# Ten graph stages of a GNN and mixture-of-experts kernel: a loop of five turns, or straight code

### What does this kernel compute?

```python
edge_index = jnp.stack([src, dst])                       # 103125 edges, 3125 nodes, 256 wide
xn = _layernorm(x, axis=-1)
x = x + _L0_gnn_ref(xn, edge_index, ...) + _L0_mix_ref(xn[None], ...)[0]
x = x + _L0_ffn_ref(_layernorm(x, axis=-1)[None], ...)[0]
return x

# _L0_gnn_ref
agg = jax.ops.segment_sum(x[src], dst, num_segments=N)
h = jax.nn.relu(agg @ W_rel + b_rel + x @ W_root)        # 512 wide
gates = h @ W_ih.T + b_ih + b_hh
i, f, g, o = jnp.split(gates, 4, axis=-1)
c = jax.nn.sigmoid(i) * jnp.tanh(g)
h_lstm = jax.nn.sigmoid(o) * jnp.tanh(c)
return h_lstm @ W_fc + b_fc

# _L0_mix_ref: linear attention within 8 heads, a fixed 256 x 256 matrix kv applied to each node
# _L0_ffn_ref: layer norm, top 2 of 8 experts, each 256 -> 1024 (gelu) -> 256, weighted sum
```

### Which lines change?

The loop over turns becomes a loop of the program that writes the kernel, so that ten stages stand one behind the other in the instruction stream of each engine. Group numbers, values of waits and addresses in them are constants. The operations, their order, the tiles and the semaphores stay.

```diff
 def each_stage(eng, body):

     body(Stage(0, 0, 0, TPG, TPG, False))
-    with eng.Fori(0, (FULL_GROUPS - 2) // 2) as i:
+    for i in range((FULL_GROUPS - 2) // 2):
         body(Stage(2 * i + 1, i, 1, TPG, TPG, True))
         body(Stage(2 * i + 2, i + 1, 0, TPG, TPG, True))
     g = FULL_GROUPS - 1
```

### Where does the old version spend its time?

One profiled execution on the slowest core, in us unless ns is written; L12 is line 12 of the kernel. 1 busy time (PEld: TensorE's weight loads), 2 busy tenths in 40 slices (PEclk: granted clock), 3 DMA queues, 4 the chain that ended last, 5 costly groups with the idle time before them and its releaser, 6 DMA issues. The chain is left out here.

```text
span 1214.7 us, 25994 instructions
## 1 busy us (share of the span) xinstructions
PE 1033.3 (85%) x8618; PEld 992.4 (82%) x8619; DVE 687.3 (57%) x1803; ACT 525.6 (43%) x1259; POOL 295.1 (24%) x337
## 2 busy tenths in 40 slices
PE   1535899998999999899899999952998999999993
PEld 1325789998998999899899989942998999999993
DVE  6996556656566565666656554123554554645552
ACT  4531344352433435244342532203665666666662
POOL 6100000202011020211102022020537555635622
PEclk9956899999998999999999999555999999999997
DMA  7431000101011010101101011016654664575424
GB/s 244 132 97 49 2 15 13 45 1 44 4 41 41 4 44 1 44 8 37 45 1 44 1 36 27 1 28 223 154 138 106 156 176 99 125 189 134 92 36 131
DMA packets 66443, 85.20 MB, mean 70 GB/s; under 512 B 8416, under 2 KB 57824, under 8 KB 66172
## 3 DMA queue, kind: packets, MB, share of 16 engines
q1 hardware_dynamic: 41004, 52.07, 14.4%
q0 software_dynamic: 25360, 32.00, 12.0%
HBM read 61.36 MB, written 25.83 MB: 72 GB/s over the span
## 5 line engine op out<-in xcount | busy, mean ns | idle before, releaser
L210 PE MATMUL bank<-hTh,w_ihh 128*128 128x250 f32 (+1 forms) x624 | 194.0, 311 | 4.5 <-DVE hTl L1547 4.5
L212 PE MATMUL bank<-hTh,w_ihl 128*128 128x250 f32 (+1 forms) x624 | 180.8, 290 | 0.0
L211 PE MATMUL bank<-hTl,w_ihh 128*128 128x250 f32 (+1 forms) x624 | 180.6, 289 | 0.0
L2021 DVE TENSOR_TENSOR gTl<-bank,gTh 128x256 fp32r<-128x256 f32 x224 | 94.9, 424 | 149.1 <-ACT gTh L1883 142.8
L667 POOL DMA_INDIRECT rows_d<-rows,posu x50 | 64.2, 1285 | 461.7 <-DVE posu L1525 370.8
L875 PE MATMUL bank<-oh_k,oh_a 125*128 125x225 f16 x1050 | 138.8, 269 | 33.4 <-DVE oh_k L1228 33.4
L715 ACT ACTIVATE counts<-bank 128x450 f16<-128x450 f32 x175 | 95.5, 547 | 136.5 <-PE bank L875 130.4
L885 PE MATMUL bank<-counts,xn 128*128 128x250 f16 (+1 forms) x1300 | 151.0, 269 | 2.5 <-issue 2.5
L1228 DVE TENSOR_TENSOR oh_k<-iota_row,k_tab 125x1356 f16<-125x1356 f16 x175 | 150.5, 860 | 0.0
L1877 ACT ACTIVATE bank<-bank,colsT 128x256 f32<-128x256 f32 x224 | 100.1, 447 | 103.3 <-PE bank L212 82.2
L210 PE MATMUL bank<-xTh,w1h 128*128 128x256 f32 x448 | 129.7, 289 | 10.6 <-POOLq L1793 4.3
(11 more groups left out here) (245 smaller groups left out, 2232.1 us busy)
## 6 DMA issues: line engine op xcount, KB each, us to landing
raw_e<-in_L_ffn_W SPq DMA_DIRECT2D x32, 512.0 KB, 7.2
x_blk<-rows_d SPq DMA_DIRECT2D x29, 260.0 KB
w1h<-in_L_ffn_W POOLq DMA_DIRECT2D x7, 1024.0 KB, 10.2
w2h<-in_L_ffn_W POOLq DMA_DIRECT2D x7, 1024.0 KB, 13.2
out<-acc_d SPq DMA_DIRECT2D x1, 3125.0 KB, 12.2
raw<-in_L_gnn_W_ih SPq DMA_DIRECT2D x6, 512.0 KB, 3.6
xn_row<-xn_d SPq DMA_DIRECT2D x12, 250.0 KB
x_row<-in_x SPq DMA_DIRECT2D x12, 250.0 KB
```

The costliest lines, as they stand in the source:

```text
L210: nc.tensor.matmul(out, lh, rh, start=start, stop=False)
L211: nc.tensor.matmul(out, lh, rl, start=False, stop=False)
L212: return nc.tensor.matmul(out, ll, rh, start=False, stop=stop)
L2021: v_.tensor_tensor(gT[1][:, m, :], g32[m % 2][:, 0:SLOTS], gT[0][:, m, :], ALU.subtract).then_inc(gl_ready, 1)
```

### How long did it take before?

| | us |
|---|---|
| median of 3 runs | 1218.37 (1214.88 to 1221.26) |
| the profiled execution | 1216.32, its span 1214.7 |
| PE busy | 1033.3 (85%) |
| DVE busy | 687.3 (57%) |
| ACT busy | 525.6 (43%) |
| POOL busy | 295.1 (24%) |
| granted TensorE clock, mean | 0.929 |

### What happened to the run time?

The kernel now needs 1.1% less time.

| | before | after |
|---|---|---|
| median, us | 1218.07 (1214.88 to 1221.26, 4 runs) | 1204.43 (1203.14 to 1205.32, 4 runs) |
| ratio | | 0.9887, 95% interval 0.9860 to 0.9915 |
| the profiled execution, us | 1216.32, span 1214.7 | 1205.32, span 1203.7 |
| mean granted clock | 0.929 | 0.931 |

A forecast was written before the change was run, and what follows sets the result against it. The prediction took TensorE to bound the kernel in the ten looped stages. From 1218.4 us it took off 7.6 for four jumps and 1 for register arithmetic: about 1210 us, range 1204 to 1217.

The forecast's parts named there:

- The path: Ten looped stages: TensorE bounds them, waiting 7.2 us for the loop at four places and 14.8 us for VectorE's first one-hot tile.
- The sum of the jumps: At four jumps back to the loop head: TensorE's pause before the transposes goes, 4 x 1.90 = 7.6 us.
- Register arithmetic: ScalarE's and VectorE's short handoffs at stage borders: computing wait values and addresses goes, 0.1 us a stage, 1 us in all.
- the dip near 385 us: Fall of the granted clock inside the loop: it may come or go; nothing was counted for it.
- The rival with more code to fetch: Ten straight stages each pay one 1.87 us fetch pause: 11.1 us more, about 1230 us; slower by over 0.5%: chance 0.07.

### Why the direction was right and the size too small

**The main cause.** TensorE stood still for 1.5 to 2.0 us at each of four jumps back to the head of the loop, and behind three of the eight pauses in the two traces of the loop its granted clock stood at half (0.50) over the head of the next stage. A kernel in straight code, without any jump, with only a wait of 1.7 us put in at the same four borders, took 1216.6 us against 1204.4 without the waits and 1218.5 with the loop. So the pause with what follows it is worth about 12 of the 13.6 us that the change gained. (The first and the last time are from one chip; the 1204.4 us were not measured beside them.)

The pause itself reads as the fetch of instructions. The instruction queue q8 had 60 packets wherever TensorE jumped back four times and 52 in the changed kernel, in the one with waits in place of jumps and in the one where only VectorE looped (53 in straight code with registers, whose trace has 25668 instructions against 24629). TensorE went on 1.62 to 1.76 us after such a packet had landed, at 13 jumps of 13.

The prediction was 1210 us and the kernel took 1204.4, a gain of 13.6 us where 8.4 were forecast. That lies at the lower end of the range of 1204 to 1217 us.

**The path was read rightly.** The prediction said that TensorE bounds the ten stages, that it waits for the loop itself at four borders (7.2 us) and that VectorE's first one-hot tile remains as a wait of some 1.5 us. (It counted nine waits for that tile and about 25 us of waits in all; the rows have ten, and its own terms add up to 27. The 0.98 MB of instructions that it gives for the whole run leave out the second queue's 0.16. None of this enters the sum.) After the change the four pauses are gone, and that wait is 1.53 us at each border of stages 2 to 10. With the loop left on TensorE alone the kernel took 1216.7 us, so its jump is the one on the path. With the loop on VectorE alone it took 1210.3 us: 0.5 us a border by the timeline, and in the trace 5 us of half clock, behind two of its four jumps and in stage 1.

**The sum of the jumps, 4 x 1.90 = 7.6 us, was about right for the pauses themselves.** Stages that ended in a jump took 53.0 to 53.6 us in two traces of the loop and 51.3 to 51.4 after: 8.0 us for the four in the first trace and 7.7 in the second, register arithmetic included.

**Register arithmetic, 1 us by estimate, was about right for the stages.** Straight code that worked out its stage numbers in registers had stages 51.4 us apart in place of 51.3. That kernel took 1206.8 us, 2.4 more than with constants. In its trace 0.5 us of this lie in stages 2 to 10 and 1.8 in stage 1, at half clock (0.50) for 3.4 us; whether the registers brought that is not shown.

**The step that failed was the clock, for which the prediction counted nothing.** It saw the dip near 385 us, said that it may come or go, and left it out of the sum. But the dip, 0.50 from 386 to 392 us, stood behind a jump's pause of 2.02 us, and after the change the clock is 1.00 over all ten stages of the trace (175.56 to 689.35 us). In the two traces of the loop the clock fell to 0.50 behind one jump of four and behind two of four; the stages with it took 2.1 us more than in the changed kernel in the first trace, and 1.3 and 1.0 us more in the second. Over the two traces of the loop, the one of TensorE's loop alone and the one of waits in straight code it fell behind 9 of 16 pauses: the nine were 1.55 to 2.02 us long, the seven without a fall 1.45 to 1.87 us. Behind the 18 borders of stages 2 to 10 in the changed kernel and in the one with registers, where TensorE waits 1.49 to 1.63 us at a time, it stayed at 1.00. Falls stood at borders without a jump of TensorE, too: three of the nine behind plain waits of 1.69 us in straight code, and, with the loop on VectorE alone and no stop before the transposes, two behind the four waits of 2.02 to 2.08 us for the tile. The four runs after have mean clocks of 0.930 to 0.932; the 21 of before lie at 0.922 to 0.931, median 0.925. For the second trace of before the ten stages add up: against the changed kernel 7.7 us in the four stages that end in a jump, 2.3 us in the two with half clock behind a jump (52.59 and 52.52 us against 51.32 and 51.48), 1.8 us in stage 1, which has half clock (0.50) at its head as well, and nothing in the other three; 11.9 us measured. At the border of stage 1 TensorE waits longer for the one-hot tile than at the others, 2.1 us in both traces of before and 1.9 after. The clock fell there in three of all eight traces, one of them the straight code with registers, each time behind a wait of 2.0 to 2.1 us; it stayed at 1.00 in two others with 2.1 us and in the three with 1.9. So the 1.8 us of stage 1 belong to no jump back.

In the ten stages of all eight traces, half clock stands 15 times, always at 0.50 and each time behind a wait of TensorE of 1.55 to 2.09 us, whether at a jump, at a plain wait or at the one-hot tile (behind the jump over four stages it also lies in the 5.55 us that follow). Between them the clock is 1.00. What sets it, no run shows.

**The rival with more code to fetch fell.** It said that straight code has to be fetched once per stage and pays one pause for each, 11 us more in all. The instruction queues moved 1.14 MB before and 1.08 MB after, and TensorE has no idle time put down to issue in the ten stages of straight code. The traces show two packets of q8 and a pause of 1.45 to 2.02 us at each of TensorE's 12 jumps back over two stages of code. In ten stages of straight code q8 moved a packet every 8.7 to 19.1 us, and no such pause is there.

Stage 11, straight code in both kernels, gave some back in the traced execution: 50.2 us against 48.0, with a wait of 1.72 us for the low part of agg in place of 0.66 and a clock of 0.50 from 711 to 714 us behind it. Taken to the end of the kernel the stretch is the same, 514.4 us after against 515.6 and 514.3 before.

**What stays open.** Stages and pauses explain 10.2 and 11.9 us in the two traces of the loop, and both traced executions (1216.3 and 1217.5 us) lie below the median of its runs, 1218.5 to 1218.8. The last 2 to 3 us are not traced. The median of the mean clocks of its runs, lower than that of the traced ones (0.925 against 0.929), points to more falls; it doesn't show where. Why a given pause brings the fall and another of the same length doesn't was not tried.

### What carries over to other kernels?

Where an engine that bounds the kernel runs a loop with a long body, look in its waits for idle time put down to issue at the head of the loop, count the turns, and write the loop out. Price a pause of TensorE by what follows it too: here the stages behind three of four pauses of 1.69 us began at a clock of 0.50, and the four pauses, 6.8 us in all, cost about 12 us. Cutting the number of jumps is not the same as removing them: one jump in place of four took 1216.2 us. Read the packets of the instruction queues: 60 in q8 with TensorE looping, against 52 without, told here which engine waits for its code.

### What did the runs show of the hardware that was not expected?

The cost of a jump back isn't a constant of the engine. TensorE's took 1.45 to 2.06 us over bodies of two and of four stages. VectorE's took about 0.8 us over two stages in a kernel where only it looped, and 6.54 us over four stages in a kernel where all five engines jumped at the same border; that single border cost 9 us with the clock behind it. The instruction queue q14 tells the two apart: it carried nothing within 6 us of VectorE's jumps over two stages, and one packet at the jump over four, which had landed 1.67 us before VectorE went on. The packet moved only 4.6 us after VectorE's last work. Whether the longer body calls for it was not tried, nor whether the other engines' jumps or the transfers that start there (the DMA share was 0.67 near its end) held it back.

Behind a wait of TensorE of 1.49 to 1.63 us at each of 18 borders of straight code the granted clock stayed at 1.00. Behind one of 1.69 us, followed by one of 1.42 us for the tile, it fell to 0.50 at three of four.
